# A metaformer of two mixture-of-experts layers: a table without wrapped copies, and dense experts in tiles of 64 rows by 64 columns

## The chip, the core and the metric

One core of one Trainium2 chip runs the whole program in one launch. The metric is the time on the device in microseconds; each kernel is run several times and the median counts. The profile is one execution of the same program, taken by the hardware profiler.

## The reference

The input `x` is 16 frames of 64 channels of 56 by 56 pixels, fp32. Two blocks follow one another, and each adds to `x`:

```python
x = x + _L0_conv_ref(_ln_c(x), ...)      # gates by a 3-D convolution, gated channels shifted by one frame
t = t + _L0_ffn_ref(_ln_t(t), ...)       # 8 experts, top 2 of them per token
x = x + _L1_conv_ref(_ln_c(x), ...)      # 3x3 convolution with the signs of its weights
t = t + _L1_ffn_ref(_ln_t(t), ...)       # 8 experts, top 2 per frame, then a layer norm
```

What matters here is the first block. Its convolution multiplies two groups of 16 channels by gates, and the gated rows are rolled by one frame (one group forward, one backward, the last frame meeting the first):

```python
y_l = jnp.roll(y_l, -1, axis=2) + (x_l - y_l)
y_r = jnp.roll(y_r, 1, axis=2) + (x_r - y_r)
```

Its experts (64 to 256 to 64 channels) are weighted by the softmax of the two best gate logits:

```python
for e in range(E):
    h = jax.nn.gelu(xf @ W1[e] + b1[e], approximate=False)
    out = out + w_dense[:, e:e + 1] * (h @ W2[e] + b2[e])
```

## The kernel before

`x` stays on chip as 56 tiles (`X`), each of 128 partitions (64 channels of two frames, the halves `a` = 0 and 1) by 448 columns (8 rows of 56 pixels). Eight pairs of frames have seven tiles each (`KT` = 7, `NT` = 56). fp32 throughout: a matmul in fp32 stands in the profile as two weight loads and two matmul records. All stages are blocks with instructions written out per engine; semaphores order them, and each block ends with a barrier. Every wait below is a semaphore wait in the engine's own stream, so what stands behind it waits too.

**Stage 1** (to about 167 us) normalises and sums for the gates, and puts the gated groups' rows into `z` on chip. **The gate stage** (the block at L422 to L478) sums the gates, takes the tanh on ScalarE, spreads them by matmuls (L469), and VectorE multiplies `z` by them (L444), four tiles per `k`, `k` from 0 to 6. SyncE waits for the four tiles of a `k` and then issues four stores to the table `Z` in DRAM, all on its own queue: the upper and the lower half of all tiles with this `k` (L432), and the tile of the last pair and that of the first pair once more (L435, L436), to positions before the first and after the last tile. So `Z` has 56 + 14 tiles, and a tile one pair further or back is always at a plain offset. SyncE waits for all 28 stores; the block's end waits for SyncE.

**Stage 3** (from 231 us) loads `Z` in groups of four tiles, five transfers each (`load`, L585 to L589): the tile's own rows, and for each half the rows of a neighbouring pair of frames. The count of landed bytes is a constant, 80 per group (16 per transfer). Then it adds, normalises, writes the rows of 32 tiles for sorting by expert pair, and ranks them.

**The dense experts** take the other 24 tiles (`DT`), in two halves of 12 tiles, before and after the stage that takes the sorted rows in blocks. One step is one expert `e` of one tile `n`: 24 tiles by 8 experts are 192 steps. TensorE's order per step (`body`) is `ups` of the next step, then `downs` of this one. `up` (L1150): for each of two chunks `s` of 128 hidden channels, two matmuls, one per half `a`, contract 64 rows into 128 columns (64*128) and write `hidden_psum`. ScalarE applies the gelu with the bias (L1280). `downs` (L1165): two chunks are summed in PSUM, again one matmul per half `a`, 128 rows into 64 columns (128*64), into `y_psum` buffer `e % 2`. TensorE waits there for the product of two steps ago (`weighted`, E*n + e - 1). VectorE adds the bias and multiplies by the token's weight in one instruction (L1338), does a step of the top-2 choice for a later tile where one is due (`SLOT`), and adds the product into `X` (L1346). The first half of the dense experts is a loop on each engine (`units`), the second is written out.

**What runs beside it.** In the first half POOL sends the sorted rows to DRAM, 16 indirect transfers for each pair of tiles (L518). SyncE waits for all of them before it loads the first block (L1084, L1090), and TensorE turns that block's rows at L1202. In the second half POOL gathers the results, 8 indirect transfers per tile (L1069); every third step TensorE turns such a tile (`turn_back`, L1175), and VectorE adds it (L1328). SyncE loads tokens and the weights' rows (`w_bc`, L912) for the tile two further on when a tile is done.

The rest, the blocks of sorted rows between the halves and all that follows 1652 us, is untouched.

## Time and profile before

| | |
|---|---|
| median of three runs | 2334.19 us (2328.31 to 2334.66) |
| the profiled execution | 2330.48 us |
| its span | 2328.6 us |
| TensorE matmul busy | 2074.6 us (89%) |
| VectorE, ScalarE, POOL busy | 61%, 57%, 41% |
| mean granted TensorE clock | 0.941 |
| up matmuls (L1150), down matmuls (L1165) | 345.6 and 332.6 us |

The busy time of an engine counts when any of its instructions runs; matmuls overlap and their ends are modelled. A line of the timeline gives the start, the duration, the engine (PE is TensorE's matmul, PEld its weight load, DVE VectorE, ACT ScalarE, SPq a transfer issued by SyncE), the line of the kernel, the operation, what it writes and reads, and how many were merged (x8); in brackets stands the idle time before it and what ended it.

### The profile page before, as it was taken

The page shows a single profiled execution, that of the slowest core. Times are in us where ns is not written, and L with a number is a line of the kernel's source. Part 1 is how long each engine was busy: PE and PEld are TensorE (multiplying, and loading weights), DVE is VectorE, ACT ScalarE, POOL GpSimd, SP SyncE. Part 2 cuts the span into 40 slices and gives each one's busy share as a digit, 9 for nine tenths or more (in the row PEclk, how much of TensorE's full clock was granted, in tenths as well). Part 3 has the DMA queues.
Part 4 walks back from the last instruction along what each step waited for, and adds up shares of the span by engine and source line. Part 5 has one row for each costly group of instructions (what it writes and reads, how often), then busy time and mean ns, then how long its engine had stood idle before and what let it go on. Part 6 is the DMA issues. An engine that isn't in the chain of part 4 may idle for free. (4 is left out here: it accounts for less than half of the span.)

```text
span 2328.6 us, 38739 instructions
## 1 busy us (share of the span) xinstructions
PE 2074.6 (89%) x11032; PEld 1040.7 (45%) x11032; DVE 1430.4 (61%) x3114; ACT 1329.6 (57%) x2442; POOL 944.8 (41%) x989
## 2 busy tenths in 40 slices
PE   8965677776999999999999999999699999669996
PEld 4432344343333334555555333333388887523332
DVE  7962488984444445666666434444378788638888
ACT  6740344323555555777777545555366666458885
POOL 3430000034777772111111577777266666312122
PEclk9986899867999999999999999999799999889998
DMA  7765444424544556555555334443001010123431
GB/s 230 229 141 140 103 102 98 105 61 135 132 120 113 120 130 148 142 138 141 139 138 141 72 69 96 98 106 80 13 32 41 36 39 36 40 70 117 119 110 66
DMA packets 170192, 243.63 MB, mean 105 GB/s; under 512 B 54844, under 2 KB 140965, under 8 KB 166885
## 3 DMA queue, kind: packets, MB, share of 16 engines
q1 hardware_dynamic: 138612, 195.25, 33.0%
q0 software_dynamic: 22912, 32.61, 5.8%
q10 hardware_dynamic: 8560, 14.47, 2.1%
q8 instruction: 51, 0.84, 0.2%
q14 instruction: 57, 0.46, 0.1%
HBM read 157.98 MB, written 77.82 MB: 101 GB/s over the span
## 5 line engine op out<-in xcount | busy, mean ns | idle before, releaser
L1280 ACT ACTIVATE hidden<-hidden_psum,b 128x896 f32<-128x896 f32 x384 | 366.2, 1004 | 305.4 <-PE hidden_psum L1150 304.0
L1338 DVE SCALAR_TENSOR_TENSOR weighted<-y_psum,b,w_bc 128x448 f32<-128x448 f32 x192 | 131.2, 683 | 388.6 <-PE y_psum L1165 375.3
L1150 PE MATMUL hidden_psum<-tokens,w 64*128 64x448 f32 x1536 | 345.6, 569 | 15.0 <-DMA b<-in_b 11.7
L1165 PE MATMUL y_psum<-hidden,w 128*64 128x448 f32 x1536 | 332.6, 555 | 1.6 <-DVE weighted L1338 1.6
L209 ACT ACTIVATE ln_r<-ln_var,eps 128x448 f32<-128x448 f32 x224 | 142.4, 636 | 314.3 <-PE ln_var L198 189.0
L518 POOL DMA_INDIRECT scr_sorted<-moved_rows,position x256 | 259.6, 1014 | 77.7 <-issue 73.1
L1069 POOL DMA_INDIRECT moved_rows<-scr_sorted_out,position x256 | 251.8, 984 | 79.8 <-issue 77.1
L1293 ACT ACTIVATE hidden<-hidden_psum,block_weights 128x256 f32<-128x256 f32 x560 | 220.0, 475 | 91.5 <-PE hidden_psum L1214 91.4
L169 PE MATMUL ln_xc<-X,centre 128*128 128x448 f32 (+1 forms) x448 | 222.7, 581 | 18.5 <-DVE xn L230 7.3
L1150 PEld LDWEIGHTS hidden_psum<-tokens,w 64*128 64x128 f32 x1536 | 133.6, 188 | 197.5 <-ACT hidden L1280 100.5
L220 DVE SCALAR_TENSOR_TENSOR ln_q<-ln_var,ln_rr 128x448 f32<-128x448 f32 x224 | 139.0, 621 | 126.5 <-ACT ln_rr L215 125.1
L1061 POOL DMA_DIRECT2D scr_sorted_out<-block_rows_out x140 | 75.5, 539 | 342.0 <-DVE block_rows_out L1370 342.0
L1477 PE MATMUL conv_psum<-pad_hi,conv_sign 128*128 128x448 f32 x504 | 207.1, 411 | 0.9 <-POOL pad_lo L1587 0.9
L184 POOL TENSOR_TENSOR ln_sq_lo<-ln_sq,ln_sq_hi 128x448 fp32r<-128x448 f32 x112 | 152.5, 1362 | 120.4 <-ACT ln_sq L177 120.4
L1165 PEld LDWEIGHTS y_psum<-hidden,w 128*64 128x64 f32 x1536 | 93.9, 136 | 217.8 <-issue 171.6
L1477 PE MATMUL conv_psum<-pad_lo,conv_sign 128*128 128x448 f32 x504 | 187.7, 372 | 0.0
L223 DVE SCALAR_TENSOR_TENSOR ln_g<-ln_q,ln_r 128x448 f32<-128x448 f32 x224 | 174.9, 781 | 7.7
L177 ACT ACTIVATE ln_sq<-ln_xc 128x448 f32<-128x448 f32 x224 | 121.0, 540 | 84.2 <-PE ln_xc L169 83.8
L1214 PE MATMUL hidden_psum<-block_tokens,block_weights 64*128 64x256 f32 x1120 | 160.8, 405 | 4.0 <-DVE block_tokens L1358 1.9
L230 DVE SCALAR_TENSOR_TENSOR xn<-ln_xc,ln_g 128x448 f32<-128x448 f32 x224 | 139.9, 624 | 30.3 <-DMA gated<-xn 10.6
L1935 POOL TENSOR_TENSOR ln_sq<-ln_sq,ln_r 128x448 f32<-128x448 f32 x56 | 62.6, 1155 | 227.5 <-DVE ln_sq L1974 227.5
L1226 PE MATMUL y_psum<-hidden,block_weights 128*64 128x256 f32 x1120 | 152.7, 394 | 0.0
(201 smaller groups left out, 3253.8 us busy)
## 6 DMA issues: line engine op xcount, KB each, us to landing
w_bc<-scr_wtok SPq DMA_DIRECT2D x48, 896.0 KB
block_weights<-in_pair_w SPq DMA_DIRECT2D x140, 258.5 KB, 2.8
scr_xn<-xn SPq DMA_DIRECT2D x80, 224.0 KB, 1.9
out<-out_tile SPq DMA_DIRECT2D x56, 224.0 KB, 2.4
X<-in_x ACTq DMA_DIRECT2D x13, 896.0 KB, 6.2
tokens_plus_y<-scr_xn SPq DMA_DIRECT2D x49, 224.0 KB, 2.6
scr_sorted<-zero SPq DMA_DIRECT2D x56, 165.0 KB, 4.3
block_rows<-scr_sorted SPq DMA_DIRECT2D x140, 66.0 KB, 2.5
```

Of the source, the lines that this page charges most:

```text
L169: pe.matmul(self.xc[:, b, 0:TW], CEN[:], x, start=True, stop=True).then_inc(self.centred, 1)
L184: pool.tensor_tensor(self.sq_lo[:, b], self.sq[:, b], self.sq_hi[:, b].bitcast(F32), ALU.subtract)\
L223: dve.scalar_tensor_tensor(out=self.g[:, b], in0=self.q[:, b], scalar=-3.0, in1=self.r[:, b], op0=ALU.add, op1=ALU.mult).then_inc(self.g_d ...
L518: pool.indirect_dma_start(XS, bass.IndirectOffsetOnAxis(pos[:, 16 * j + g:16 * j + g + 1], 0), rows_[:, sub, ROWW * im:ROWW * im + ROWW], ...
L1069: pool.indirect_dma_start(gathered(k)[:, C * g:C * g + C], None, YS, bass.IndirectOffsetOnAxis(pos[:, i:i + 1], 0)).then_inc(got[k % 4], 16)
L1150: mm = pe.matmul(hp[:, s % 2, a, 0:TW], w1[rows_of, s * P:(s + 1) * P], S[rows_of, b, :], start=True, stop=True)
L1165: mm = pe.matmul(yp[C * a:C * a + C, e % 2, 0:TW], w2[:, e, c, :], hs[:, s % (2 * CH0), a, :], start=(c == 0), stop=(c == CH0 - 1))
L1214: mm = pe.matmul(hp[:, c, h, 0:BT], wpb[rows_of, m % 4, c * P:(c + 1) * P], xs[rows_of, m % 2, :], start=True, stop=True)
L1226: mm = pe.matmul(y_psum(m % 2)[C * h:C * h + C], wpb[:, m % 4, at:at + C], hidden(m % 2, c, h), start=(c == 0), stop=(c == CH0 - 1))
L1280: act.activation(hs[:, k % (2 * CH0)], hp[:, k % 2, :, 0:TW], ACT.Gelu, bias=b1[:, e, c:c + 1])\
L1293: act.activation(hidden(m % 2, c, h), hp[:, c, h, 0:BT], ACT.Gelu, bias=wpb[:, m % 4, PWC - 5 + 2 * c + h:PWC - 4 + 2 * c + h]).then_inc(b ...
L1477: mm = pe.matmul(o, cw[:, t9, :], src[:, pair, ROWS * k + dy:ROWS * k + dy + ROWS, dx:dx + WW], start=(t9 == 0 and part == 0), stop=(t9 == ...
```

## The change

The table `Z` has 56 tiles, no copies. Its stores are split over two queues: SyncE stores the upper half of each `k`, ScalarE the lower. The loads of stage 3 compute the tile number modulo 56 and become two transfers where a group of four would run over the end (`runs`); the waits count accordingly (`loaded_by`). In the dense experts each up matmul becomes two, one per 64 hidden channels, and each down matmul two, one per 64 of the 128 contracted rows; these two write different `y_psum` buffers. VectorE now adds the bias to the first buffer, adds the second, and multiplies by the weights, in three instructions with a new tile `joined_halves`, and TensorE waits for the second of them (`joined`) of the step before. TensorE's loop over the first half is written out.

```diff
-    Z = dram("scr_gated", [NT + 2 * KT, 4 * HALF, TW])
+    Z = dram("scr_gated", [NT, 4 * HALF, TW])
...
+                def store(engine, h):
+
+                    for k in range(KT):
+                        engine.wait_ge(gated, 4 * (k + 1))
+                        engine.dma_start(Z.rearrange("(f h k) c w -> h k c f w", h=2, k=KT)[h, k],
+                                         z[C * h:C * h + C, :, k, :]).then_inc(stored, 16)
...
-                    for k in range(KT):
-                        sp.wait_ge(gated, 4 * (k + 1))
-                        for h in range(2):
-                            sp.dma_start(Z[KT:KT + NT].rearrange("(f h k) c w -> h k c f w", h=2, k=KT)[h, k],
-                                         z[C * h:C * h + C, :, k, :]).then_inc(stored, 16)
-
-                        sp.dma_start(Z[k], pair_rows(NP - 1)[:, k]).then_inc(stored, 16)
-                        sp.dma_start(Z[KT + NT + k], pair_rows(0)[:, k]).then_inc(stored, 16)
-                    sp.wait_ge(stored, 16 * 4 * KT)
+                    store(sp, 0)
+                    sp.wait_ge(stored, 16 * 2 * KT)
...
                         act.activation(gt[0:used, i], gps[0:used, i, 0:TW], ACT.Tanh, bias=gb[0:used]).then_inc(tanhed, 1)
+                    store(act, 1)
...
+            def runs(first):
+
+                m = first % NT
+                k = min(4, NT - m)
+                return [(0, m, k)] if k == 4 else [(0, m, k), (k, 0, 4 - k)]
+
+            def parts(n, left, right):
+
+                return ((C, n, 0, (0, 4 * HALF)), (0, n, 1, left), (HALF, n - KT, 1, right),
+                        (2 * HALF, n + KT, 0, left), (3 * HALF, n, 0, right))
+
+            def loaded_by(n):
+
+                return sum(16 * len(runs(first)) for g in range(n // 4 % 2 * 4, n + 1, 8)
+                           for first in (g, g, g - KT, g + KT, g))
...
+                        for at, first, a, (c0, c1) in parts(n, left, right):
+                            for i, m, k in runs(first):
+                                sp.dma_start(win[at:at + c1 - c0, b, i:i + k], Z[m:m + k, 2 * HALF * a + c0:2 * HALF * a + c1]
+                                             .rearrange("k c w -> c k w")).then_inc(z_in[b], 16)
...
-                            pe.wait_ge(z_in[n // 4 % 2], 80 * (n // 8 + 1))
+                            pe.wait_ge(z_in[n // 4 % 2], loaded_by(n))
...
-                        for a in range(2):
-                            rows_of = slice(C * a, C * a + C)
-                            mm = pe.matmul(hp[:, s % 2, a, 0:TW], w1[rows_of, s * P:(s + 1) * P], S[rows_of, b, :],
-                                           start=True, stop=True)
+                        for j in range(2):
+                            for a in range(2):
+                                rows_of, half = slice(C * a, C * a + C), slice(C * j, C * j + C)
+                                at = s * P + C * j
+                                mm = pe.matmul(hp[half, s % 2, a, 0:TW], w1[rows_of, at:at + C], S[rows_of, b, :],
+                                               start=True, stop=True)
...
-                                wait(pe, weighted, E * (2 * u + b) + e - 1)
+                                wait(pe, joined, E * (2 * u + b) + e)
                             for a in range(2):
-                                mm = pe.matmul(yp[C * a:C * a + C, e % 2, 0:TW], w2[:, e, c, :], hs[:, s % (2 * CH0), a, :],
-                                               start=(c == 0), stop=(c == CH0 - 1))
+                                for r in range(2):
+                                    half = slice(C * r, C * r + C)
+                                    mm = pe.matmul(yp[C * a:C * a + C, r, 0:TW], w2[half, e, c, :],
+                                                   hs[half, s % (2 * CH0), a, :],
+                                                   start=(c == 0), stop=(c == CH0 - 1))
...
-                    for u in units(pe, D1 - 1):
+                    for u in range(D1 - 1):
...
-                            dve.scalar_tensor_tensor(out=pr[:, e % 2], in0=yp[:, e % 2, 0:TW], scalar=b2[:, e:e + 1],
-                                                     in1=WB[:, b, e, :], op0=ALU.add, op1=ALU.mult).then_inc(weighted, 1)
+                            wait(dve, weighted, E * n + e)
+                            dve.tensor_scalar(both[:], yp[:, 0, 0:TW], b2[:, e:e + 1], None, ALU.add).then_inc(halved, 1)
+                            dve.wait_ge(halved, E * n + e + 1)
+                            dve.tensor_tensor(both[:], yp[:, 1, 0:TW], both[:], ALU.add).then_inc(joined, 1)
+                            dve.wait_ge(joined, E * n + e + 1)
+                            wait(dve, summed, E * n + e - 1)
+                            dve.tensor_tensor(pr[:, e % 2], both[:], WB[:, b, e, :], ALU.mult).then_inc(weighted, 1)
```

## Rows read from the trace of the kernel before

**Rows 1.** Timeline of the gate stage, SyncE's issues and VectorE (start, duration).

```profile
192.19 1.35 SPq L432 DMA_DIRECT2D scr_gated<-gated  x2
193.58 1.73 SPq L435 DMA_DIRECT2D scr_gated<-gated  x1
195.36 2.16 SPq L436 DMA_DIRECT2D scr_gated<-gated  x1
197.56 0.60 SPq L432 DMA_DIRECT2D scr_gated<-gated  x1
...
208.67 0.62 DVE L444 TENSOR_TENSOR gated<-gate_bc_psum,gated 128x448 f32<-128x448 f32 x1 [0.87 <-PE gate_bc_psum L469]
...
227.06 2.14 SPq L436 DMA_DIRECT2D scr_gated<-gated  x1
231.32 0.36 SPq L591 DMA_DIRECT2D shift_sel<-in_shift_sel  x1
```

**Rows 2.** Stretches: us, busy by engine (PE, PEld, DVE, ACT, POOL), PEclk, DMA share, GB/s.

```profile
210.00:220.00 10.00, 0.00 (x0) 0.00 (x0) 0.00 (x0) 0.00 (x0) 0.00 (x0) 0.50 0.87 218
```

**Rows 3.** Timeline of one dense step, TensorE's matmuls and weight loads, and VectorE.

```profile
632.52 1.72 PE L1165 MATMUL y_psum<-hidden,w 128*64 128x448 f32 x8
632.95 0.14 PEld L1165 LDWEIGHTS y_psum<-hidden,w 128*64 128x64 f32 x2 [0.23 <-ACT hidden L1280]
633.33 0.14 PEld L1165 LDWEIGHTS y_psum<-hidden,w 128*64 128x64 f32 x2 [0.23 <-issue]
634.18 1.77 PE L1150 MATMUL hidden_psum<-tokens,w 64*128 64x448 f32 x8
634.30 0.68 DVE L1338 SCALAR_TENSOR_TENSOR weighted<-y_psum,b,w_bc 128x448 f32<-128x448 f32 x1 [1.94 <-PE y_psum L1165]
...
637.66 0.68 DVE L1338 SCALAR_TENSOR_TENSOR weighted<-y_psum,b,w_bc 128x448 f32<-128x448 f32 x1 [1.95 <-PE y_psum L1165]
```

**Rows 4.** Timeline where the dense experts' first half ends, and one transfer group's landing.

```profile
883.28 0.94 POOL L518 DMA_INDIRECT scr_sorted<-moved_rows,position  x1 [0.30 <-issue]
...
885.53 0.37 SPq L1084 DMA_DIRECT2D block_rows<-scr_sorted  x1
...
892.57 0.68 DVE L1338 SCALAR_TENSOR_TENSOR weighted<-y_psum,b,w_bc 128x448 f32<-128x448 f32 x1
...
893.30 0.41 PE L1202 MATMUL w_psum<-ident,block_rows 128*64 128x128 f32 x2 [0.94 <-DVE weighted L1338]
...
block_rows<-scr_sorted SPq DMA_DIRECT2D x140, 66.0 KB, 2.5
```

**Rows 5.** The gathers (duration min/median/max, first and last start) and two turned tiles.

```profile
L1069 POOL DMA_INDIRECT moved_rows<-scr_sorted_out,position x256: 918/927/1520, 1303.8 to 1632.4; - x128
...
1343.64 0.66 PEld L1175 LDWEIGHTS w_psum<-ident,moved_rows 112*128 112x128 f32 x4 [7.38 <-DMA moved_rows<-scr_sorted_out,position]
...
1644.63 0.60 PE L1175 MATMUL w_psum<-ident,moved_rows 112*128 112x112 f32 x4
```

**Rows 6.** Transfers of the gate stage: count, KB each, median us to landing.

```profile
scr_gated<-gated SPq DMA_DIRECT2D x14, 448.0 KB, 4.8
scr_gated<-gated SPq DMA_DIRECT2D x14, 112.0 KB, 4.5
```

**Rows 7.** Timeline of the first stage, the gate matmuls of one tile.

```profile
17.93 0.78 PE L326 MATMUL gate_psum<-xn,gate_w 128*32 128x112 f32 x24
```

**Rows 8.** Timeline, VectorE: dependent instructions, the dense experts' start, and a turned tile.

```profile
254.15 0.62 DVE L220 SCALAR_TENSOR_TENSOR ln_q<-ln_var,ln_rr 128x448 f32<-128x448 f32 x1 [1.73 <-ACT ln_rr L215]
254.81 0.62 DVE L223 SCALAR_TENSOR_TENSOR ln_g<-ln_q,ln_r 128x448 f32<-128x448 f32 x1
...
577.62 0.68 DVE L1338 SCALAR_TENSOR_TENSOR weighted<-y_psum,b,w_bc 128x448 f32<-128x448 f32 x1 [13.29 <-DMA w_bc<-scr_wtok]
...
583.58 0.69 DVE L1338 SCALAR_TENSOR_TENSOR weighted<-y_psum,b,w_bc 128x448 f32<-128x448 f32 x1 [1.58 <-PE y_psum L1165]
...
1618.08 0.61 DVE L1328 TENSOR_TENSOR X<-X,w_psum 128x448 f32<-128x448 f32 x1
```

More of the change, by code:

```diff
@@ L422, in build @@
             with nc.Block() as block:
-                def pair_rows(j):
-                    return z[C * (j % 2):C * (j % 2) + C, j // 2]
+                def store(engine, h):
[3 more added lines that the diff above has]
+                                         z[C * h:C * h + C, :, k, :]).then_inc(stored, 16)
                 @block.sync
                 def _(sp):
-                    for k in range(KT):
-                        sp.wait_ge(gated, 4 * (k + 1))
-                        for h in range(2):
-                            sp.dma_start(Z[KT:KT + NT].rearrange("(f h k) c w -> h k c f w", h=2, k=KT)[h, k],
-                                         z[C * h:C * h + C, :, k, :]).then_inc(stored, 16)
-                        sp.dma_start(Z[k], pair_rows(NP - 1)[:, k]).then_inc(stored, 16)
-                        sp.dma_start(Z[KT + NT + k], pair_rows(0)[:, k]).then_inc(stored, 16)
-                    sp.wait_ge(stored, 16 * 4 * KT)
+                    store(sp, 0)
+                    sp.wait_ge(stored, 16 * 2 * KT)
                 @block.vector
@@ L578, in load @@
                     def load(n, b):
-                        def gated(tile_of, a, c0, c1):
-                            return Z[tile_of:tile_of + 4, 2 * HALF * a + c0:2 * HALF * a + c1].rearrange("k c w -> c k w")
                         left, right = (0, HALF), (HALF, 2 * HALF)
-                        sp.dma_start(win[C:P, b], Z[n + KT:n + KT + 4].rearrange("k c w -> c k w")).then_inc(z_in[b], 16)
-                        sp.dma_start(win[0:HALF, b], gated(n + KT, 1, *left)).then_inc(z_in[b], 16)
-                        sp.dma_start(win[HALF:2 * HALF, b], gated(n, 1, *right)).then_inc(z_in[b], 16)
-                        sp.dma_start(win[2 * HALF:3 * HALF, b], gated(n + 2 * KT, 0, *left)).then_inc(z_in[b], 16)
-                        sp.dma_start(win[3 * HALF:C, b], gated(n + KT, 0, *right)).then_inc(z_in[b], 16)
+                        for at, first, a, (c0, c1) in parts(n, left, right):
+                            for i, m, k in runs(first):
+                                sp.dma_start(win[at:at + c1 - c0, b, i:i + k], Z[m:m + k, 2 * HALF * a + c0:2 * HALF * a + c1]
+                                             .rearrange("k c w -> c k w")).then_inc(z_in[b], 16)
                     sp.dma_start(sel[:], A["shift_sel"]).then_inc(consts, 16)
@@ L986, in build @@
             pr = sbuf(ctx, "weighted", [P, 2, TW])
+            both = sbuf(ctx, "joined_halves", [P, TW])
             wpb = sbuf(ctx, "block_weights", [P, 4, PWC])
@@ L996, in build @@
             yp = psum(ctx, "y_psum", [P, 2, 512])
-            up_done, gelu_done, down_done, weighted, summed = (
-                sem(ctx, "p4_" + s) for s in ("up", "gelu", "down", "weighted", "summed"))
+            up_done, gelu_done, down_done, weighted, summed, joined, halved = (
+                sem(ctx, "p4_" + s) for s in ("up", "gelu", "down", "weighted", "summed", "joined", "halved"))
             pid_in, turned, turned_in = (sem(ctx, "p4s_" + s) for s in ("pid", "turned", "turned_added"))
```

## The prediction, made before the change was timed

> **What bounds the kernel now.** I read the timeline of each stage that the diff touches, then asked for each which wait ends last. Three places matter.
>
> The gate stage. From 192.2 us on, SyncE issues for each of seven k two stores of 448 KB (0.6 to 0.7 us each) and two of 112 KB, which take 1.73 and 2.16 us to issue; the next k begins 5.37 us after the first [rows 1]. Over seven k the last issue starts at 227.06, while VectorE finished its last gated tile at 208.67 + 0.62 = 209.3 [rows 1]. The next stage waits for all stores; its first issue comes at 231.32 [rows 1]. While this runs, TensorE does nothing, the DMA engines are 0.87 busy and move 218 GB/s [rows 2]. So 22 us of this stage are stores alone. Whether SyncE's issue or the DMA engines set their rate, a share of 0.87 leaves open.
>
> The dense experts, 192 steps (one expert of one tile). A step takes 637.66 - 634.30 = 3.36 us [rows 3]. TensorE hardly rests in it: a group of eight down matmuls starts at 632.52, the next up group at 634.18, while the last down matmul still drains [rows 3]. Inside a group, pairs run side by side, and one pair follows the other after 633.33 - 632.95 = 0.38 us [rows 3]. Eight pairs are 3.0 us; the other 0.35 us of a step go into the two turns between the shapes 64*128 and 128*64.
>
> What stands beside the dense steps. In the first half POOL sends sorted rows until 883.28 + 0.94, SyncE can load the first block at 885.53 only, and TensorE turns to it at 893.30, 0.05 us after VectorE's last weighted tile (892.57 + 0.68) [rows 4]. TensorE is the later one, but by little: a load of block rows lands in 2.5 us [rows 4], so from 885.53 + 2.5 = 888.1 on POOL's side would be the bound. In the second half POOL gathers 256 times from 1303.8 to 1632.4, 1.289 us each or 10.3 us per tile [rows 5]; TensorE turns tile 2 back at 1343.64 after waiting 7.4 us for gathers, and tile 30 at 1644.63 [rows 5].
>
> **The change part by part.** *Gate stage.* 14 stores of 112 KB go, 14 of 448 KB stay: 6.42 of 8.03 MB [rows 6]. SyncE and ScalarE issue seven each; at 0.65 us that is 4.6 us per queue, hidden behind the data; ScalarE has nothing else to do after its second tanh. First store at 192.2 as before. The 39.1 us from 192.2 to 231.3 are 8.03 MB at 218 GB/s, 36.8 us, and 2.3 us of start and landing. If the DMA engines stay at 218 GB/s, 6.42 MB take 29.4 + 2.3 = 31.7 us, 7.4 less. If they can be filled (218/0.87 = 250 GB/s), it is 25.7 + 2.3 = 28.0 us, 11.1 less. The floor, whatever the rate, is the last gated tile and a landing of 4.8 us, 214 [rows 1, 6]. I take 9.5 us, between the first two, since the 5.37 us period was already there in the first k, when nothing had queued [rows 1], which speaks for an issue-side limit. The Trainium skill (Trainium Kernel Development and Optimization, Key Constraints) says that queues of several engines share the same 16 DMA engines, and that issuing from more than one saves issue time alone; by it the gain is 7.4 if the engines are the limit here and 11.1 if the issue is.
> In the next stage the wrapped tiles cost two more loads (first tiles 4 and 48, each split in two), 0.4 us of SyncE each, in a stage where SyncE has long gaps: nothing. The bytes loaded are the same.
>
> *Up and down in 64*64 tiles.* Each call becomes two of half the width, so a wave is four tiles beside one another in the same 0.38 us, and a step has still eight waves. What the trace has nearest is the gate matmul of the first stage: 24 records of 128*32, four column tiles at a time, in 0.78 us [rows 7]; so eight instructions for a wave of four are issued in well under 0.38 us. No row has two row and two column tiles at once. The turns go: both groups have one shape. TensorE alone would then need 3.0 us per step.
> But the down products of the two row halves now take both y buffers, and the next down group waits for `joined` of this one. What is queued behind that wait on TensorE is the down group itself and the up group after it. The loop: from the first down load to VectorE's start 634.30 - 632.52 = 1.78 us [rows 3]; the add of the bias 0.68 (the row with PSUM and a per-partition scalar) [rows 3]; 0.04 to the dependent next one (254.81 - 254.15 - 0.62) [rows 8]; the add of the second half 0.61 (the row that reads PSUM) [rows 8]; 0.05 to TensorE [rows 4]. Sum 3.16 us. The up group (1.5 us) fits beside the VectorE part. So a step takes 3.16, not 3.0: VectorE's chain becomes the bound, and 0.20 us of the 3.36 are won. VectorE's own work is two adds from PSUM, the product, mostly one top-2 step and the add into X, about 2.8 us, which fits; where a turned tile (0.61) is added as well it is up to 3.25, so about every third step of the second half loses 0.1, 1 us in all there (its range: 0 to 3). ScalarE's two activations (about 2 us) keep their slack. Double the number of TensorE instructions and its loop written out cost nothing that I can see: the steps of the second half are written out already and have the same 3.36 us.
>
> *What the 0.20 us are worth.* First half: 95 steps give 19 us, less 3.5 at the start, where VectorE found two down groups ready behind the weights' load and will find one: the fourth step came 583.58 - 577.62 = 6.0 us after the first [rows 8], and three steps of 3.16 are 9.5. But POOL's sends don't move, and only 893.3 - 888.1 = 5.2 us can be taken; I count 4.5 (bounds: 0 if the load of rows or weights lands late, 5 at most). So 11 us of the 15.5 are lost to POOL, and TensorE waits for it instead.
> Second half: tile 2 comes when its gathers land, so the gain counts from there: 28 tiles of 3 steps of 0.20 = 16.8 us. TensorE's pace per tile was (1644.63 - 1343.64)/28 = 10.75 us and becomes 10.15, just below POOL's 10.3. Tile 30 would be asked for at 1627.8; its last gather is issued at 1303.8 + 247 x 1.289 = 1622.2 and lands some 2 us later, but where a load of the weights lies in front it comes late (tile 2: issued 1333.4, usable 1343.6). I take off 2 for such waits and 1 for VectorE: 14 us (bounds 5 and 18).
>
> The block stage between them and the rest after 1652 us are not touched: 0.
>
> Sum: 9.5 + 4.5 + 14 = 28 us. The profiled execution took 2330.48 us (span 2328.6), so 2302.5; the median of three runs is 2334.19, 3.7 above it. Against the median it is 2306. I say 2304.
>
> **The rivals.**
> *A. TensorE's own pace.* VectorE starts sooner after the shorter last wave, and a step takes 3.0 to 3.05. For it: the drain at the turn is gone. Against it: both VectorE operations must read PSUM before the next down group. It can win no more than POOL lets it: first half 5, second half 18, gate stage 11: 34 us, 2296 to 2300. Chance 0.10.
> *B. The join eats the dense gain.* If semaphore steps or VectorE's order add 0.15 us, a step is 3.3, the first half still hides it, the second gives 4, the gate stage 9.5: 2315 to 2322. Nothing in the rows asks for it, but the loop has four hand-overs where it had none. Chance 0.15.
> *C. Slower: the four tiles don't all run beside one another.* The place is each up and down wave. If two row tiles that share a column group (or the reverse) take turns, a step is 16 waves, 6.0 us: 192 x 2.65 = 510 us more, 2830. It decides from a step of 3.39 on, where 180 steps x 0.03 and the 3.5 at the start have used up the 9.5 of the gate stage. Against it: row pairs and column pairs each run side by side now [rows 3], as do four columns [rows 7]. Chance 0.05.
> *D. Slower: weight loads come out of cover.* Two of the four tiles share their rows, and if their loads had to wait for running matmuls, eight loads of 0.14 us [rows 3] make 1.1 us, a step of 4.1 and 142 us more: about 2465. Against it: in the down group two loads of all 128 rows (0.14 us each) start beside matmuls on those same rows, and pairs still follow at 0.38 [rows 3]. The Trainium skill (TensorE: Matmul & The Clock Gate, Part 3, The mechanism) says that a load overlaps running matmuls only where the row group differs; by that rule D would hold, and the trace disagrees with it, 0.38 us per pair. Chance 0.04.
> *E. The wrapped copies weren't what cost.* DMA engines at their limit for this pattern, both queues in each other's way, and the gate stage gives 3 instead of 9.5: 2311. Chance 0.08.
>
> **How the numbers follow.** The forecast with all three parts has 0.58, and 2304. Its own range, from the bounds of the terms (7.4 + 3 + 8 to 11.1 + 5 + 16, from 2330 to 2334) is 2298 to 2316. A and E lie near it and B goes up to 2322; 2295 to 2321 leaves out the slower cases and the edges, about 2 in 10. Two executions of this kernel differ by about 0.3% (7 us), so that is what counts as no change. Faster: the forecast, A, E and most of B, 0.85. Same: the rest of B and cases where gate stage and dense part cancel, 0.06. Slower: C, D, 0.09.
>
> **What would show it.** Right: the gated stores' last landing near 221; up and down groups in one shape, 448-column waves of four at 0.38; a step of 3.16 with TensorE waiting for the join; POOL's last send where it was relative to its first, and TensorE waiting for block rows at 888.1 less the gate stage's gain; waits for gathers late in the second half. Wrong: a step under 3.1 (A), above 3.25 (B), above 3.39 (C, D); stores that end after 226 (E).

## The result, and the profile of the changed kernel

The changed kernel takes 2316.64 us (median of 4 runs, 2310.58 to 2318.03), the kernel before in the same session 2331.25 us (4 runs, 2328.06 to 2334.66). The two medians are 14.6 us apart; the ratio of the runs is 0.9924, interval 0.9899 to 0.9949, which makes the kernel some 18 us faster, 12 to 24. Gains below are by such ratios. The forecast was 2304 and the gain 28. The profiled execution took 2310.58 us (span 2308.8), at the fast end of its four.

This table gives the length of each stage in the two profiled executions. It is worked out from the timeline: the stage bounds are the first store of the gated rows, the first load of the next stage, the first send of POOL's second group, TensorE's first turn of block rows, POOL's first gather, TensorE's last turned tile, and the end.

| stretch, us | before | changed |
|---|---|---|
| stores of the gated rows | 39.1 | 24.8 |
| shifted windows and routing | 318.6 | 315.7 |
| dense experts, first half | 343.3 | 345.3 |
| blocks of the sorted rows | 410.5 | 413.9 |
| dense experts, second half (to the last turned tile) | 346.9 | 338.3 |
| the rest | 678.0 | 680.4 |

The changed kernel also began its stores 1.7 us earlier. Single profiles vary: the second row, of whose work the change only splits a few loads, reached 312.5 to 320.7 over all kernels of this study, without order by kernel, and the last, which it leaves alone, 678.0 to 683.6. So only the first and the fifth difference speak by themselves. The others are read below from inside their stages.

**The gate stage.** Stretches of the changed kernel (us, busy by engine, PEclk, DMA share, GB/s), to be held against [rows 2]:

```profile
192.00:196.00 4.00, 4.00 (x16) 2.27 (x15) 4.00 (x9) 0.00 (x0) 0.00 (x0) 1.00 0.93 218
...
204.00:208.00 4.00, 1.89 (x3) 0.33 (x1) 1.68 (x3) 0.00 (x0) 0.00 (x0) 0.50 1.02 337
208.00:212.00 4.00, 0.00 (x0) 0.00 (x0) 0.00 (x0) 0.00 (x0) 0.00 (x0) 0.50 0.99 301
```

The stores that are left now move 301 to 337 GB/s, where the kernel before moved 218 at a share of 0.87. A share of busy time isn't a share of the attainable rate. A second limit is near: VectorE ends its last gated product at 206.55, and the last store is issued 0.03 us later (before it was issued 17.8 us later) and lands 8.3 us after that, behind the stores still under way.

**A dense step.** Timeline of the changed kernel around the step of [rows 3]:

```profile
634.56 0.24 PEld L1178 LDWEIGHTS y_psum<-hidden,w 64*64 64x64 f32 x8 [0.79 <-issue]
634.59 1.73 PE L1178 MATMUL y_psum<-hidden,w 64*64 64x448 f32 x16
...
635.75 0.18 PEld L1161 LDWEIGHTS hidden_psum<-tokens,w 64*64 64x64 f32 x4 [0.19 <-issue]
636.12 1.71 PE L1161 MATMUL hidden_psum<-tokens,w 64*64 64x448 f32 x16
...
636.39 0.68 DVE L1353 TENSOR_SCALAR joined_halves<-y_psum,b 128x448 f32<-128x448 f32 x1 [0.54 <-PE y_psum L1178]
...
637.11 0.62 DVE L1355 TENSOR_TENSOR joined_halves<-y_psum,joined_halves 128x448 f32<-128x448 f32 x1
...
637.85 0.24 PEld L1178 LDWEIGHTS y_psum<-hidden,w 64*64 64x64 f32 x8 [0.79 <-issue]
```

Read it as the loop that the prediction drew: down group, bias add, second half added, next down group. It takes 637.85 - 634.56 = 3.29 us (3.28 over many steps) instead of 3.36. Sixteen instructions now make four waves, 0.37 to 0.38 us apart (635.75 to 636.12), and the up group starts after the down group without a turn. So four 64*64 tiles run beside one another, and the four loads of a wave (0.18 us together) lie under running matmuls.

**The start of the first half**, TensorE and VectorE of the changed kernel and then a stretch of it, against [rows 8]:

```profile
558.39 0.68 DVE L1353 TENSOR_SCALAR joined_halves<-y_psum,b 128x448 f32<-128x448 f32 x1 [13.55 <-DMA w_bc<-scr_wtok]
...
559.88 3.27 PE L1178 MATMUL y_psum<-hidden,w 64*64 64x448 f32 x16 [6.18 <-DVE joined_halves L1355]
562.89 2.69 PE L1161 MATMUL hidden_psum<-tokens,w 64*64 64x448 f32 x16
...
563.20 0.68 DVE L1353 TENSOR_SCALAR joined_halves<-y_psum,b 128x448 f32<-128x448 f32 x1 [1.75 <-PE y_psum L1178]
...
567.15 0.68 DVE L1353 TENSOR_SCALAR joined_halves<-y_psum,b 128x448 f32<-128x448 f32 x1 [1.21 <-PE y_psum L1178]
```

```profile
558.00:565.00 7.00, 5.12 (x28) 1.99 (x32) 4.68 (x9) 0.31 (x1) 5.48 (x7) 0.51 1.01 224
```

While VectorE waits for the gate weights' load, TensorE used to work one down group ahead; now it must wait for the join, 6.18 us, and then its clock is at the lower level (granted clock 0.51 between 558 and 565, the level of 1.2 GHz): the group of 16 takes 3.27 us instead of 1.73. The fourth step comes 12.0 us after the first, against 6.0 in [rows 8].

**The end of the first half and the first blocks**, SyncE and TensorE and a stretch of the changed kernel, against [rows 4]:

```profile
863.83 0.36 SPq L1093 DMA_DIRECT2D block_rows<-scr_sorted  x1
...
876.23 0.41 PE L1216 MATMUL w_psum<-ident,block_rows 128*64 128x128 f32 x2 [2.12 <-DVE weighted L1358]
876.63 1.12 SPq L920 DMA_DIRECT2D w_bc<-scr_wtok  x2
...
880.28 0.34 SPq L1099 DMA_DIRECT2D block_weights<-in_pair_w  x1
...
889.67 2.08 PE L1228 MATMUL hidden_psum<-block_tokens,block_weights 64*128 64x256 f32 x8 [2.94 <-issue]
```

```profile
892.00:896.00 4.00, 4.00 (x18) 2.11 (x18) 1.76 (x7) 1.10 (x3) 0.00 (x0) 0.50 0.08 17
```

Block rows were on their way at 863.83, 12 us before TensorE wanted them: the first half isn't bound by POOL here, it still waits for the dense chain. Behind the `w_bc` load (two times 896 KB) the small loads of the fourth block come late, and TensorE stands before 889.67. The kernel before had the load at the same place, 0.40 us after the first turned block (893.30), and a shorter wait:

```profile
893.70 1.12 SPq L912 DMA_DIRECT2D w_bc<-scr_wtok  x2
...
906.44 1.13 PE L1214 MATMUL hidden_psum<-block_tokens,block_weights 64*128 64x256 f32 x8 [1.44 <-DMA block_rows<-scr_sorted]
```

So the fourth block's first matmuls start 13.1 us after the first turn before and 13.4 now. What differs is what follows: after 1.44 us of standing the eight matmuls take 1.13 us, after 2.94 us they take 2.08, with the granted clock at 0.50 (892 to 896). TensorE stands longer because it arrives sooner, 10.5 us after the first turn against 11.7.

**The second half** (timeline, turned tiles, against [rows 5]):

```profile
1327.27 0.66 PEld L1189 LDWEIGHTS w_psum<-ident,moved_rows 112*128 112x128 f32 x4 [4.01 <-DMA moved_rows<-scr_sorted_out,position]
1340.26 0.39 PEld L1189 LDWEIGHTS w_psum<-ident,moved_rows 112*128 112x128 f32 x4 [0.71 <-issue]
...
1621.21 0.60 PE L1189 MATMUL w_psum<-ident,moved_rows 112*128 112x112 f32 x4
```

Tile 2 to tile 30 take 293.9 us, 10.50 per tile, against 10.75.

### The profile page after: what moved, and what is told of

It is laid out like the page before. It is cut to its first block and busy times, and to the rows that moved or that the text cites. A ratio compares the mean times of both kernels' runs of the same rounds, so it can differ in the third digit from the quotient of the medians.

```text
span 2308.8 us, 45473 instructions
## 1 busy us (share of the span) xinstructions
PE 2046.9 (89%) x14104; PEld 1055.2 (46%) x14104; DVE 1669.7 (72%) x3498; ACT 1327.7 (58%) x2442; POOL 948.4 (41%) x989
## 5 line engine op out<-in xcount | busy, mean ns | idle before, releaser
L1178 PE MATMUL y_psum<-hidden,w 64*64 64x448 f32 x3072 | 334.4, 550 | 17.5 <-DVE joined_halves L1355 9.6
L1161 PE MATMUL hidden_psum<-tokens,w 64*64 64x448 f32 x3072 | 334.4, 547 | 15.9 <-DMA b<-in_b 12.5
L1353 DVE TENSOR_SCALAR joined_halves<-y_psum,b 128x448 f32<-128x448 f32 x192 | 131.3, 684 | 129.8 <-PE y_psum L1178 104.6
L1178 PEld LDWEIGHTS y_psum<-hidden,w 64*64 64x64 f32 x3072 | 117.2, 134 | 227.3 <-issue 198.6
L1161 PEld LDWEIGHTS hidden_psum<-tokens,w 64*64 64x64 f32 x3072 | 127.0, 134 | 164.5 <-issue 137.8
L230 DVE SCALAR_TENSOR_TENSOR xn<-ln_xc,ln_g 128x448 f32<-128x448 f32 x224 | 139.9, 625 | 29.8 <-DMA gated<-xn 10.2
```

The costliest lines, as they stand in the source:

```text
L1161: mm = pe.matmul(hp[half, s % 2, a, 0:TW], w1[rows_of, at:at + C], S[rows_of, b, :], start=True, stop=True)
L1178: mm = pe.matmul(yp[C * a:C * a + C, r, 0:TW], w2[half, e, c, :], hs[half, s % (2 * CH0), a, :], start=(c == 0), stop=(c == CH0 - 1))
```

## The experiments

### The parts by themselves: e1_gate_only, e2_dense_only

The first has the new gate stage with the dense part of before, the second the reverse.

```diff
 e1: -wait(pe, joined, E * (2 * u + b) + e)
     +wait(pe, weighted, E * (2 * u + b) + e - 1)
     ...up, down and VectorE's code as before the change
 e2: ...stores, copies and loads of the gated rows as before the change
```

> The change's gate part alone (table of 56 tiles, two queues), dense experts as before. In the trace of the changed kernel the stores took 24.8 us from the first issue to the next stage's first, 39.1 before. If the parts are separate, this kernel has the same 24 to 26 us, and the time is 13 to 19 us below before. If the gate part owed something to the dense part, or the stage after it gained by chance, less: 8 to 13.

> The dense part alone (64*64 tiles, the join on VectorE), gate stage as before. My theory now: a step of 3.28 us, 2 us lost in the first half (slower start, no help later), 8 to 9 won in the second: 5 to 9 us below before. The forecast on record had 18.5 for this part. A rival, that the block stage's 3 us more belong to the dense part, gives 3 to 5.

Measured: e1 2316.49 us (6 runs; ratio 0.9936, 0.9922 to 0.9950), that is 15 us of gain; e2 2326.98 us (7 runs; 0.9971, 0.9960 to 0.9982), 7 us. The store stretch was 25.7 us in e1, 39.1 in e2; the second half 346.8 in e1 and 339.5 in e2. So the gate stage gave more than its term (9.5), the dense part well under half of its term (18.5), and the two add up to the whole within the intervals. But e1 took as long as the whole change (2316.49 and 2316.64 us): what the dense part gives on top of the gate part isn't told from noise by these two, only by e2 against the kernel before.

### What held the gate stores: e3_one_queue, e4_copies_two_queues

Both with the dense part of before. e3 leaves the copies out but issues all fourteen stores from SyncE; e4 keeps the copies and spreads the stores over two queues.

```diff
 e3: -store(sp, 0)
     +for k in range(KT): ... for h in range(2): sp.dma_start(...)
     -store(act, 1)
 e4: +sp.dma_start(Z[KT + NT + k], pair_rows(0)[:, k]).then_inc(stored, 16)
     +act.dma_start(Z[k], pair_rows(NP - 1)[:, k]).then_inc(stored, 16)
```

> The table without copies, but all 14 stores on SyncE's queue. If one queue is the limit (218 GB/s whatever is stored), the stores take 6.42/0.218 = 29.4 + 2.3 = 32 us instead of 39: 7 us won. If the two copies were what held the queue (1.73 and 2.16 us to issue each), they take about 25 us, as with two queues: 14 won. If the DMA engines were at their limit, also 32.

> The copies kept (8.03 MB), the four stores of a k split over SyncE and ScalarE, two each. If one queue is the limit, two bring 310 GB/s as in the changed kernel: 25.9 + 2.3 = 28 us instead of 39, 11 won. If the copies hold a queue, each queue still has one per k: 33 to 37 us, 2 to 6 won. If the DMA engines were at their limit, 39 us and nothing won.

Measured: e3 2317.4 us (0.9939, 0.9923 to 0.9956), store stretch 24.0; e4 2320.75 us (0.9943, 0.9925 to 0.9961), store stretch 29.8. Stretches of e4, and then of e3, columns as above:

```profile
200.00:204.00 4.00, 4.00 (x13) 2.43 (x12) 2.66 (x6) 0.00 (x0) 0.00 (x0) 0.50 1.00 335
...
212.00:216.00 4.00, 0.00 (x0) 0.00 (x0) 0.00 (x0) 0.00 (x0) 0.00 (x0) 0.50 0.98 312
```

```profile
200.00:204.00 4.00, 4.00 (x13) 2.26 (x10) 2.80 (x5) 0.00 (x0) 0.00 (x0) 0.50 0.99 327
```

| gated rows | one queue | two queues |
|---|---|---|
| with the copies (8.0 MB) | 39.1 | 29.8 |
| without (6.4 MB) | 24.0 (e3) | 24.8, 25.7 (changed, e1) |

The DMA engines can move 310 to 335 GB/s of this pattern, copies or not. One queue with the copies among its stores can't feed them (218 GB/s; the four issues fill 5.24 of the 5.37 us of a k). Without the copies one queue can (327 GB/s), so the second queue is worth nothing here. The copies differ from the other stores in size and in pattern; which of the two slows the one queue wasn't separated. Taking the copies out of the one queue gives 15 us: about 5 for 1.6 MB less at 325 GB/s (29.8 - 24.8 shows the same 5) and about 10 for the rate (39.1 - 29.8 = 9.3). The Trainium skill (Trainium Kernel Development and Optimization, Key Constraints) says that issuing from several engines saves only the issue time; the table agrees from both sides, 9.3 us where issue was the limit and nothing where it wasn't.

### Which half of the dense change: e5_up_tiles_only, e6_one_product

Both are the changed kernel but for the down products. e5 has up in 64*64 tiles and down as before, with its two buffers and one VectorE operation. e6 keeps both in 64*64 tiles, and VectorE reads the first half of each down product alone: the second half, from y's other buffer, is left out of the sum, and TensorE waits for `weighted` of the step before.

```diff
 e5: -for r in range(2): ... pe.matmul(yp[C * a:C * a + C, r, 0:TW], w2[half, e, c, :], ...)
     +pe.matmul(yp[C * a:C * a + C, e % 2, 0:TW], w2[:, e, c, :], ...)
 e6: -wait(pe, joined, E * (2 * u + b) + e)
     +wait(pe, weighted, E * (2 * u + b) + e)
     +dve.scalar_tensor_tensor(out=pr[:, e % 2], in0=yp[:, 0, 0:TW], ... op0=ALU.add, op1=ALU.mult)
```

> Changed kernel, but only the up matmuls in 64*64 tiles; down as before (128*64, two y buffers in turn, one VectorE instruction for bias and weight). If any change of shape between the groups costs a turn, the step stays at 3.3 to 3.36 us. If only the change of the row size or of the column size counts, one of the two turns may shrink: 3.15 to 3.25. If small tiles alone were faster or slower than 0.38 us per wave, up groups show it. Time: 2314 to 2318 us in the first case.

> Leaves out the second half of each down product: VectorE takes y buffer 0 alone with one instruction, and TensorE waits for that one; all matmuls are there. It measures TensorE's own pace in 64*64 tiles. My theory: a step of 3.0 us (eight waves, no turn), so VectorE's chain is what makes it 3.28. A rival, that four tiles carry a cost of their own, gives 3.1 or more. The time: the first half would be held by POOL's sends (the block stage begins 336 to 338 us after the dense stage, not 345), the second by the gathers (332 to 334 instead of 338): 12 to 14 us below the changed kernel, not the 54 that 192 x 0.28 us would give.

Measured: e5 2313.22 us (4 runs; 0.9920, 0.9896 to 0.9944), step 3.32; e6 2305.29 us (6 runs; 0.9907, 0.9876 to 0.9937), step 3.01. The loads of the weights in e5 show where the turns still are:

```profile
636.49 0.20 PEld L1175 LDWEIGHTS y_psum<-hidden,w 128*64 128x64 f32 x4 [0.70 <-issue]
636.92 0.14 PEld L1175 LDWEIGHTS y_psum<-hidden,w 128*64 128x64 f32 x2 [0.23 <-ACT hidden L1290]
637.30 0.14 PEld L1175 LDWEIGHTS y_psum<-hidden,w 128*64 128x64 f32 x2 [0.23 <-issue]
638.15 0.21 PEld L1160 LDWEIGHTS hidden_psum<-tokens,w 64*64 64x64 f32 x8 [0.70 <-ACT hidden L1290]
```

VectorE in e6, one step after another:

```profile
633.54 0.69 DVE L1352 SCALAR_TENSOR_TENSOR weighted<-y_psum,b,w_bc 128x448 f32<-128x448 f32 x1 [1.54 <-PE y_psum L1178]
...
636.54 0.68 DVE L1352 SCALAR_TENSOR_TENSOR weighted<-y_psum,b,w_bc 128x448 f32<-128x448 f32 x1 [1.59 <-PE y_psum L1178]
```

In e5 it is 638.15 - 636.49 = 1.66 us from the first load of a down group to the first of the up group, where four waves of 0.376 need 1.50: each turn costs 0.16, two make 0.31, and 3.01 + 0.31 is the step of 3.32. With one shape throughout (e6) a step is 8 x 0.376 = 3.01. So half of the change buys almost nothing of the 0.35 (0.04). The Trainium skill (TensorEngine Tiling (Array Packing), Key Properties) says that changing the tiling mode drains TensorE while changing the tile doesn't; e5 against e6 agrees, 3.32 against 3.01.

e5 took as long as the full change all the same. It keeps the second buffer, so its fourth step came 5.9 us after the first and not 12.0; its first half, from VectorE's first step to its 96th, took 311.3 us, the changed kernel's 315.8 and before 314.9. It gives that back in the second half (343.9 against 338.3). e6 shows another bound: its first half of dense steps took 288.9 us, 26 less than before, and then TensorE waited for POOL's rows, as the forecast had it for the change itself:

```profile
843.83 1.74 PE L1178 MATMUL y_psum<-hidden,w 64*64 64x448 f32 x16 [0.90 <-DVE weighted L1352]
863.58 0.61 PE L1216 MATMUL w_psum<-ident,block_rows 128*64 128x128 f32 x2 [18.01 <-DMA block_rows<-scr_sorted]
```

### The hand-over of the join: e7_wait_on_load, e8_scalar_lifts

The changed kernel's first down load starts 0.12 us after the join ends, where the sum had 0.05. TensorE had two waits ahead of it, one on `joined` and one on the activations, which takes an instruction of its own; a third, again on the activations, stood in the middle of the group. The up group ahead has already waited for these activations, so e7 leaves both of these waits out, and the join's wait rides on the weight load. e8 shortens the chain: ScalarE copies the first half out of PSUM, and VectorE's bias add frees the other.

```diff
 e7: -pe.wait_ge(gelu_done, ...)        (ahead of each c)
     +if c == 0 and held: wait(pe, joined, ...)     (no wait on gelu_done for either c)
 e8: +act.activation(first_half[:, t % 2], yp[:, 0, 0:TW], ACT.Copy).then_inc(lifted, 1)
     +dve.tensor_scalar(both[:], yp[:, 1, 0:TW], b2[:, e:e + 1], None, ALU.add).then_inc(halved, 1)
     +dve.tensor_tensor(both[:], first_half[:, e % 2], both[:], ALU.add).then_inc(joined, 1)
```

> Changed kernel without the down groups' waits for the gelu wherever the up group ahead has already waited for it, so that the wait for the join sits on the weight load itself and not on a semaphore instruction of its own ahead of it. If that extra instruction is in the loop, a step is 3.22 us instead of 3.28 and the time 4 to 8 us lower; if not, the step stays at 3.28 and the time within 2 us.

> As the kernel without those waits, but ScalarE copies y buffer 0 to SBUF while VectorE adds the bias to buffer 1, so that TensorE waits for one instruction of each in parallel; VectorE then adds the copy, multiplies and adds to X. If VectorE's two operations in a row are the bound, a step is 3.0 to 3.05 us, and the time is held by POOL in both halves: 10 to 14 us below the changed kernel. If ScalarE's copy delays its gelus, a step is 3.1 to 3.3 and little is won.

Measured: e7 2308.13 us (6 runs; 0.9900, 0.9876 to 0.9923), step 3.20, second half 333.5 us. e8 2332.59 us (12 runs; 1.0006, 0.9994 to 1.0019), step 3.01, and no gain at all. VectorE and a weight load in e7, and then the sends of POOL in e7, in e8 and in e6 (count: duration ns min/median/max, first and last start):

```profile
633.48 0.68 DVE L1357 TENSOR_SCALAR joined_halves<-y_psum,b 128x448 f32<-128x448 f32 x1 [0.45 <-PE y_psum L1182]
634.87 0.21 PEld L1182 LDWEIGHTS y_psum<-hidden,w 64*64 64x64 f32 x8 [0.74 <-DVE joined_halves L1359]
...
636.67 0.68 DVE L1357 TENSOR_SCALAR joined_halves<-y_psum,b 128x448 f32<-128x448 f32 x1 [0.42 <-PE y_psum L1182]
```

```profile
L515 POOL DMA_INDIRECT scr_sorted<-moved_rows,position x256: 926/942/2522, 472.8 to 868.0; - x128
```

```profile
L515 POOL DMA_INDIRECT scr_sorted<-moved_rows,position x256: 928/1016/2522, 475.3 to 889.4; - x128
```

```profile
L515 POOL DMA_INDIRECT scr_sorted<-moved_rows,position x256: 927/938/2512, 469.9 to 859.3; - x128
```

The two wait instructions cost 0.08 us per step: that is the part of the step's miss which e7 gives back. Over many steps the first load now comes 0.05 us after the join instead of 0.12, and VectorE 1.80 us after the load instead of 1.82. e8 reaches TensorE's own pace and loses it all, since POOL's sends lengthen: median 1016 ns instead of 942, the last one at 889.4 instead of 868.0. Its VectorE has three operations per step with both operands in SBUF where e7 has two, and while they follow one another some sends take 1.30 to 1.37 us. The faster step isn't the cause: e6 has the same 3.01 us, one such operation per step, and sends of 938 ns. Within e8 (585 to 845 us) the 75 sends that had such an operation beside them for at least 0.8 of their first 0.94 us took a median of 1.29 us, the 23 that had it for less than 0.2 took 0.97. So the sends lengthen beside these operations; no run changes them alone, and ScalarE's copies, new in e8 too, aren't ruled out. In the second half TensorE's weight loads waited 27.1 us for gathers in e8, 10.1 in e7.

### The load ahead of the first blocks: e9_late_load, e10_after_late, e11_gate_late, e12_spread_load

In e7 the untouched block stage took 418.5 us, 8 more than before. The rows of e7 (TensorE, then stretches):

```profile
872.86 0.38 PE L1220 MATMUL w_psum<-ident,block_rows 128*64 128x128 f32 x2 [4.07 <-DMA block_rows<-scr_sorted]
...
884.27 0.44 PE L1254 MATMUL w_psum<-ident,block_out 128*128 128x128 f32 x2
891.30 2.08 PE L1232 MATMUL hidden_psum<-block_tokens,block_weights 64*128 64x256 f32 x8 [6.59 <-DMA block_rows<-scr_sorted]
```

```profile
888.00:892.00 4.00, 0.70 (x4) 0.68 (x6) 0.00 (x0) 0.00 (x0) 0.00 (x0) 0.50 0.95 268
```

Here POOL's sends do end last in the first half: TensorE waits 4.07 us for block rows, until 2.0 us after VectorE's last product (870.85). The rows of the second and third block come late with them, so SyncE issues the `w_bc` load of tile 57 only 3.8 us after the first turn. The DMA engines are then full with it, and the fourth block waits 6.59 us behind it. e9 (from e7), e10 (from the changed kernel) and e11 (from e1) issue that load behind the block loop; e12 (from e7) cuts it into eight pieces, one behind each of the first eight block steps.

```diff
 e9 to e11: -refill(D1 - 1, 1)
             sp.wait_ge(share_done, 1)
             ...
             every_block(sp, step)
            +refill(D1 - 1, 1)
 e12: +step(n, m); if n < 8: sp.dma_start(WB[C * a:C * a + C, 1, e0:e0 + E // 4], WT[...])
```

> The kernel of e7_wait_on_load with one load moved: the tokens and the two broadcast halves of the gate weights (1.8 MB) for tile 57, which SyncE issues just before the block loop, are issued behind it. Theory: in e7 the DMA engines are busy with that load at 876 to 892 us (share 0.95 to 1.02) while TensorE waits for the rows and weights of its fourth and fifth block (idle 6.59 us before the matmul at 891.30); without it that wait goes, blocks run at about 2.9 us from the fourth on, and the block stage falls from 418.5 to 409 to 412 us; the time is 6 to 9 us under that of e7 (about 2300 us). Rival 1: the late blocks wait for their own rows behind the sends, and the load only fills a gap; the block stage stays above 416 us and the time within 2 us of e7. Rival 2: the moved load now makes the second half of the dense products wait (the second half above 336 us), and the time is that of e7.

> The changed kernel with the same load moved behind the block loop. Theory: its block stage loses 3.5 us against the kernel before in blocks four and five (turns at 15.5 and 20.2 us against 14.2 and 17.0); with the load moved the block stage falls from 413.9 to about 409.5 us and the time is 3 to 5 us under that of the changed kernel, some 2311 to 2313 us. Rival: the block stage stays at 413 to 414 us and the time within 2 us of the changed kernel's.

> The kernel of e1_gate_only (dense part as before the change) with the same load moved behind the block loop. Theory: there the load is issued after the third block's loads and just as TensorE starts on the blocks, and costs less, since TensorE comes without a gap from the dense products: the block stage falls from 410.2 to 408.5 to 410 us and the time is 0 to 2 us under e1's 2316. That would say that the loss of 3.5 to 9 us in the block stage belongs to the earlier end of the first half. Rival: it costs here what it costs in e7, and the time falls by 6 us or more, to 2310 or less.

> The kernel of e7_wait_on_load with the load of tile 57's gate weights cut in eight pieces of 224 KB, one behind each of the first eight steps of the block loop on SyncE's queue; its tokens (224 KB) stay ahead of the loop. e9 showed that the whole load, moved behind the loop, frees the first blocks (the last block's turn 398.9 us after the first, against 407.4) but then holds up the last blocks' stores (6 to 8 us), so that nothing is left of it. Theory: the 1.8 MB cost their time wherever they stand in one piece among small loads and stores, and nothing where each piece (about 0.8 us of the engines' time at 290 GB/s) fits the share of 0.4 to 0.5 that a block of 2.85 us leaves free. Then the last turn comes 398 to 402 us after the first and the block stage is 409 to 413 us against 418.5; the time is 5 to 9 us under e7's, 2299 to 2303 us, but the stage ahead of it has varied by 4 us either way in single traces. Rival: the first blocks wait for their weights behind each piece as well, the last turn comes at 405 us or later, and the time is within 2 us of e7's.

| | us, median | ratio to before | last block turned, after the first | block stage |
|---|---|---|---|---|
| e7 | 2308.13 | 0.9900 (0.9876 to 0.9923) | 407.4 | 418.5 |
| e9 | 2311.62 | 0.9905 (0.9885 to 0.9924) | 398.9 | 416.3 |
| e10 | 2315.07 | 0.9923 (0.9905 to 0.9941) | 398.1 | 415.9 |
| e11 | 2323.41 | 0.9953 (0.9936 to 0.9970) | 398.1 | 415.6 |
| e12 | 2301.94 | 0.9875 (0.9858 to 0.9892) | 399.0 | 410.1 |

In e9 the last block is turned 8.5 us sooner, as my theory had it, and yet nothing was won, which neither it nor its rivals said; the theories for e10 and e11 missed in the same way. The load, issued at 1273.61 now, meets the stores of the last blocks (SyncE and VectorE of e9):

```profile
1273.61 1.13 SPq L920 DMA_DIRECT2D w_bc<-scr_wtok  x2
```

```profile
1285.39 0.48 DVE L1389 TENSOR_SCALAR block_part<-w_psum,block_shares 128x64 f32<-128x64 f32 x2 [7.57 <-DMA scr_sorted_out<-block_rows_out]
```

e11 is the sharper case: with the old dense part, where the load had cost little at its old place, the move costs 5 us of the block stage (the whole run 7 us, with intervals that overlap). In e10 the block stage grew as well, from 413.9 to 415.9. Only against e7, where the load had come latest, did the move save 2 us of it. e12 shows the way out (its TensorE and stretch):

```profile
879.38 1.13 PE L1247 MATMUL hidden_psum<-block_tokens,block_weights 64*128 64x256 f32 x8 [0.22 <-DVE block_tokens L1398]
...
882.16 1.14 PE L1247 MATMUL hidden_psum<-block_tokens,block_weights 64*128 64x256 f32 x8
```

```profile
888.00:892.00 4.00, 4.00 (x32) 2.16 (x32) 2.47 (x11) 2.77 (x7) 0.75 (x2) 1.00 0.89 263
```

Much the same rate and share as in e7 (263 and 268 GB/s), but TensorE is busy throughout and its granted clock is 1.00. e12 computes all of the reference and is the fastest such kernel of this study: 2301.94 us, by its ratio 29 us under the kernel before. Its interval doesn't meet that of the change itself (0.9899 to 0.9949); against e7 it is 6 us, and there the intervals still overlap.

## Why the prediction was right and where it failed

The time, 2316.64 us, lies inside the stated 2295 to 2321, just outside the forecast's own 2298 to 2316, and where rival B put it (2315 to 2322). Direction and range held, but the terms did not, and that they added up this near is in part luck, as the end of this section shows.

**The gate stage, forecast 9.5 us, measured 14.3 in the stretch and 15 in e1.** The direction and the guess at an issue-side limit were right, and rival E (3 us) fell. The step that failed is the upper bound, "if they can be filled (218/0.87 = 250 GB/s)": at shares of 0.99 to 1.02 the same engines moved 301 to 337. The busy share was taken for the distance to the ceiling. With the rate of e3 in place of 250 the bytes alone would have given 6.42 MB / 325 GB/s + 2.3 = 22 us for the stretch, and the measured 24 to 25.7 lies just above. The stores' last landing, foreseen near 221, came at 214.9.

**A dense step, forecast 3.16, measured 3.28.** The mechanism was right: the join is what TensorE waits for, rival A's pace of 3.01 is real (e6, and e8, where ScalarE takes one of the two reads) but not reachable with both reads of PSUM on VectorE in a row, C and D fell. Two terms of the loop were mis-sized: the hand-over to TensorE is 637.85 - 637.11 - 0.62 = 0.12, not 0.05 (without the extra wait, in e7, it is 0.05), and from the first down load to VectorE it is 636.39 - 634.56 = 1.83, not 1.78. The other three hold within 0.02. Rival B, "the join eats the dense gain", with a step of 3.3, is what happened in this part; the prediction's own sign for it was a step above 3.25. That its chance was lower than that of the forecast by four to one was the mistake: the hand-overs had been priced at the smallest gaps that the trace showed.

Against D the prediction had set a trace row against a page. The changed kernel bears the row out: in 64*64 waves two tiles share their rows, and their loads still lie under the running matmuls, 0.38 us per wave. The Trainium skill (TensorE: Matmul & The Clock Gate, Part 3, The mechanism) has a rule that lets a load overlap only where the row group differs; by that a wave would have taken longer, and the measurement decides. What the same section says of a load into the background weight buffer, that it may be pulled ahead of running matmuls, agrees with the 0.38 us.

**The start, forecast 3.5 us lost, measured 6.1** (12.0 against 6.0 for three steps). Three steps of 3.28 would be 9.8 us, 3.9 lost. The other 2.2 us are the term that was missing: the wait for the join lets TensorE stand for 6.18 us, and the clock's lower level follows, so that the first two steps take 4.81 and 3.95 us.

**The first half, forecast 4.5 gained, measured 2.0 lost.** The step that failed is "95 steps give 19 us", and with it "11 us of the 15.5 are lost to POOL". At 3.30 instead of 3.36 per step the 92 steps after the start give 5.3 us, the start takes 6.1, and POOL was not the bound: its rows were under way 12 us before TensorE came. From VectorE's first to its 96th step that makes 315.8 us against 314.9; the rest of the 2.0 lies ahead of the first step and within what single profiles vary. The bound exists: TensorE waits 18 us for block rows in e6, and 4.07 us in e7, at 3.20 us a step. Only the gain that would reach it didn't come with the change.

**The block stage, forecast 0, measured 3.5 lost** in the changed kernel and 8 in e7. No term stood for it. Of the difference between 410.5 and 413.9 the traces place nearly all in the two turns around the fourth block's matmuls (15.5 and 20.2 us after the first turn, before 14.2 and 17.0). The `w_bc` load stood 0.40 us behind the first turn in both kernels; e2, with the dense part alone, repeats the loss (414.0), and e1, with the gate part alone, doesn't (410.2), each in one profile. 0.3 us of it is the later start of those matmuls, 2.9 us the lower clock after TensorE stood for 2.94 us instead of 1.44. In e7 the load itself came later as well, behind rows that waited for POOL. e12 takes the wait away in e7's kernel. In the changed kernel alone the gain from doing so isn't measured: e10 only moved the load.

**The second half, forecast 14, measured 8.6.** The way of reckoning (28 tiles at three steps each) was right. The 0.20 us per step were mis-sized: two of three steps gain 0.08 us each, and the one with a turned tile takes 3.71 against 3.89; that makes 0.34 per tile instead of 0.60, and 0.34 x 28 = 9.5 us, of which 7.1 are left from tile 2 to tile 30 (10.50 against 10.75), since two tiles took 11.7 and 11.1 us. Another 2.7 came ahead of tile 2, whose wait for its gathers was 4.01 us instead of 7.38, and 1.2 was lost behind tile 30.

The sum was 28: 9.5 + 4.5 + 14. It came out as 14.3 - 2.0 + 8.6 - 3.5 = 17.4, beside a ratio that says 12 to 24 (the spans of the two profiles differ by 19.8, with 2.2 from the other rows and the earlier start). The gate stage gave 5 us more than its term, the dense part with the blocks behind it 15 less: by luck one miss hid a third of the other.

## What to carry to other kernels

A second buffer given up for a better tile shape isn't free even when the steady loop hides it: count the hand-overs at what a real wait costs on that engine (0.12 us here, 0.05 where no second wait stands beside it), and look at every place where the consumer stalls for something else, and at the clock that it has afterwards. Before costing a faster stage, look up what is issued when it ends and what the next stage waits for; a large load among small ones is better cut into pieces, one per step of the loop (e12, 0.9875). And a small transfer in a queue of large ones can cost more by rate than by bytes: take it out before adding a second queue.

## What the runs showed of the hardware that was not expected

- Stores of 112 KB among those of 448 KB on one queue held the DMA engines at 218 GB/s with a share of 0.87; without them, or on two queues with them, they moved 301 to 337.
- Two semaphore waits as instructions of their own, one ahead of the weight load and one in the group, cost 0.08 us in a loop bound by them (3.28 against 3.20 us).
- A stall of TensorE has a price after its end: in the block stage a wait of 2.94 us was followed by a group of matmuls of 2.08 us at a granted clock of 0.50, one of 1.44 us by the same group in 1.13 us.
- One tile shape for all matmuls lets TensorE run a step in 3.01 instead of 3.36 us (e6, which leaves half of the sum out); changing one of the two groups saves 0.04.
- POOL's indirect sends took 1016 ns instead of 942 (medians) beside a VectorE with more work from SBUF to SBUF, and those most beside it 1.29 us; why, stays open.
